# Layer 0 attention of a two-layer kernel: softmax left undivided until read-out, its inverse sums turned on TensorE, and every fourth turned tile copied by VectorE

## The chip, the core and the metric

The kernel runs on one core of a Trainium2 chip. The core has five engines that run side by side, each through its own instruction stream in order: TensorE (PE in the profile; its weight loads are listed apart as PEld), VectorE (DVE), ScalarE (ACT), GpSimd (POOL) and SyncE (SP, which issues most transfers). They meet only at semaphores: an instruction adds one when it is done, another engine waits for a count. The metric is the device time of the whole kernel in microseconds, the median of several runs; lower is better.

## The reference, cut to what matters

The whole kernel computes two layers over x of shape (4, 56, 56, 256). The change lies in layer 0, a neighbourhood attention with 8 heads: every position looks at a 7 by 7 window of keys around it. The rest (a full attention and a mixture of experts in layer 1) is untouched.

```python
q = (x @ Wq + bq).reshape(B, nh, H, W, lr) * scale      # nh = 8 heads, lr = 4
k = (x @ Wk + bk).reshape(B, nh, H, W, lr)
v = (x @ Wv + bv).reshape(B, nh, H, W, hd)              # hd = 32
...
attn = jnp.einsum('bhijc,bhikjlc->bhijkl', q, k_win)    # k_win, v_win: the 7 x 7 windows
attn = attn + bias.transpose(0, 1, 3, 2, 4)[None]
attn = jax.nn.softmax(attn.reshape(B, nh, H, W, K * K), axis=-1)
...
out = jnp.einsum('bhijkl,bhikjld->bhijd', attn, v_win)
```

## The kernel before, in words

`layer0_attend` is the second of six stages that run one after the other, each ended by a barrier over all engines. It walks over 8 iterations (`it`: 2 groups of 4 heads by 4 images) of 28 blocks (`n`: 4 row blocks by 7 column blocks). A block holds 112 queries and the 280 keys that any of them can need, for 4 heads. A head of a block has the number `m = 4 n + hh`; its tiles rotate over 16 buffers of `P`, 8 of `PTs`, 8 columns of `mx` and `rs`, 4 buffers of `sm` and 3 PSUM banks for turned tiles (`turn_bank`), so that a reuse is held back by a semaphore. The output of a block has one PSUM bank (`OUT`).

What each engine does for one block, in the order of its stream:

- TensorE: `scores` (4 matmuls, q by k, into banks 0 to 3); for the block two back `turn` (per head one matmul of the identity with itself, then three transposes of 98 columns of P into a turn bank); for the block three back `mix` (12 matmuls, turned P by v).
- VectorE: `read_out` of the block four back (PSUM to `yT`); `maxima` (per head one fused instruction that adds the bias and gives the row's extreme `mx`); for the block one back `normalise`, twice for a pair of heads: the reciprocal of the pair's row sums `rs`, then for each head one multiplication of the whole P tile in place.
- ScalarE: per head `exponential` (P = exp(mx - sm), its row sum into `rs` by a second, short record) and then `copy_turned` of the head with the same number two blocks back (the turned tile from PSUM into `PTs`).
- GpSimd: `place`, eight casts per iteration that put the next iteration's q and k where the matmuls read them; each pair of casts waits until the scores of a row block have been made, the first one also for the loads.
- SyncE: loads of the next iteration's q, k and v, the bias tables, stores of `yT`.

No planner orders this: the order is written out by hand in the `body` functions, and each engine keeps to it.

Of the kernel before, what the change touches and what calls it, by code (L numbers as in the profile page):

```python
# [18 lines left out]
TT = 112  # L19
# [393 lines left out]
def layer0_attend(nc, A, S):  # L413
# [6 lines left out]
    with ExitStack() as ctx:  # L420
# [24 lines left out]
        PTs = sb("PTs", [CHUNK, 8, 3 * TT])  # L445
        mx = sb("mx", [TT, 8])
        rs = sb("rs", [TT, 8])
        rc = sb("rc", [TT, 8])
        yT = sb("yT", [128, N])
        PS = ctx.enter_context(nc.psum_tensor("n0_ps", [128, 8, 512], F32))  # L450

# [2 lines left out]
        bias_loaded = [sem("bias_loaded%d" % k) for k in range(3)]  # L454
        v_loaded = [sem("v_loaded0"), sem("v_loaded1")]
        scored, maxed, exped, inverted = sem("scored"), sem("maxed"), sem("exped"), sem("inverted")
        normed, turned, copied = sem("normed"), sem("turned"), sem("copied")
        mixed, out_read, stored = sem("mixed"), sem("out_read"), sem("stored")

        def since(eng, semaphore, it, each, k):  # L460
# [4 lines left out]
        def turn_bank(m):  # L465

            return PT + m % 3
# [94 lines left out]
        @block.tensor  # L562
        def _(pe):
            def scores(it, n):
                rb, tc = divmod(n, COL_BLOCKS)
                if tc == 0 and rb < 3:
                    pe.wait_ge(placed, it * 8 + 4 + 2 * rb)
                since(pe, maxed, it, U, 4 * n)
                for hh in range(4):
                    rows = slice(32 * hh, 32 * hh + 16)  # L570
                    pe.matmul(PS[0:TT, hh, 0:KEYS].rearrange("p (r c) -> p r c", c=14), qp[rows, n, :],  # L571
                              kp[rows, KEY_ROW[rb]:KEY_ROW[rb] + 20, KEY_COL[tc]:KEY_COL[tc] + 14],
                              start=True, stop=True).then_inc(scored, 1)

            def turn(it, n):
                for hh in range(4):
                    m = 4 * n + hh
                    since(pe, copied, it, U, bank_free_at(m) + 1)
                    pe.matmul(PS[0:TT, turn_bank(m), 384:384 + TT], idn[:, :], idn[:, :], start=True, stop=True)  # L579
                    pe.wait_ge(normed, it * U + m + 1)  # L580
                    for c, k0 in enumerate(CHUNK_FROM):
                        last = pe.transpose(PS[0:CHUNK, turn_bank(m), TT * c:TT * c + TT], P[:, m % RP, k0:k0 + CHUNK],  # L582
                                            idn[:, :])
                    last.then_inc(turned, 1)

            def mix(it, n):
                rb, tc = divmod(n, COL_BLOCKS)
                pe.wait_ge(copied, it * U + 4 * n + 4)
                if tc == 0:
                    pe.wait_ge(v_loaded[rb % 2], it * (2 * NV) + (rb // 2 + 1) * NV)  # L590
                since(pe, out_read, it, NBLK, n)
                for c in range(3):
                    for hh in range(4):
                        last = pe.matmul(PS[32 * hh:32 * hh + 32, OUT, 0:TT], vt[:, rb % 2, tc, c, 32 * hh:32 * hh + 32],
                                         PTs[:, (4 * n + hh) % 8, TT * c:TT * c + TT], start=(c == 0), stop=(c == 2))
                last.then_inc(mixed, 1)

            def body(it, first):
                for n in range(NBLK):
                    scores(it, n)  # L600
                    if n >= 2:
                        turn(it, n - 2)
                    elif not first:
                        turn(it - 1, NBLK - 2 + n)
                    if n >= 3:
                        mix(it, n - 3)
                    elif not first:
                        mix(it - 1, NBLK - 3 + n)

            pe.wait_ge(consts, 16)  # L610
            pe.wait_ge(zeroed, 2)
            for it in range(ITS):
                body(it, it == 0)
            turn(ITS - 1, NBLK - 2)
            mix(ITS - 1, NBLK - 3)
            turn(ITS - 1, NBLK - 1)
            mix(ITS - 1, NBLK - 2)
            mix(ITS - 1, NBLK - 1)

        @block.vector  # L620
        def _(dve):
            def maxima(it, n):
                rb, tc = divmod(n, COL_BLOCKS)
                case = 3 * ROW_CASE[rb] + COL_CASE[tc]
                for hh in range(4):
                    m = 4 * n + hh
                    since(dve, exped, it, U, m - 3)
                    dve.wait_ge(scored, it * U + m + 1)
                    dve.tensor_tensor_reduce(out=sm[:, hh, :], in0=PS[0:TT, hh, 0:KEYS], in1=bias[:, hh, case, :],  # L629
                                             scale=1.0, scalar=3.0e38, op0=ALU.add, op1=ALU.min,  # L630
                                             accum_out=mx[:, m % 8:m % 8 + 1]).then_inc(maxed, 1)

            def normalise(it, n, pair):
                m = 4 * n + 2 * pair
                dve.wait_ge(exped, it * U + m + 2)
                dve.reciprocal(rc[:, m % 8:m % 8 + 2], rs[:, m % 8:m % 8 + 2]).then_inc(inverted, 1)
                dve.wait_ge(inverted, it * (U // 2) + m // 2 + 1)
                for k in (m, m + 1):
                    dve.tensor_scalar(P[:, k % RP, :], P[:, k % RP, :], rc[:, k % 8:k % 8 + 1], None, ALU.mult)\  # L639
                       .then_inc(normed, 1)  # L640

            def read_out(it, n):
                rb, tc = divmod(n, COL_BLOCKS)
                dve.wait_ge(mixed, it * NBLK + n + 1)
                if tc == 0:
                    since(dve, stored, it, 4 * 16, 16 * (rb - 3))
                dve.tensor_copy(yT[:, 14 * W * rb:14 * W * (rb + 1)].rearrange("p (i c) -> p i c", c=W)[:, :, 8 * tc:8 * tc + 8],
                                PS[:, OUT, 0:TT].rearrange("p (i s) -> p i s", s=SUB)).then_inc(out_read, 1)

            def body(it, first, fresh):  # L650
                for n in range(NBLK):
                    if fresh and n in (0, 7, 21):
                        dve.wait_ge(bias_loaded[(0, 7, 21).index(n)], (it // B + 1) * 64)
                    if n >= 4:
                        read_out(it, n - 4)
                    elif not first:
                        read_out(it - 1, NBLK - 4 + n)
                    maxima(it, n)
                    if n >= 1:
                        normalise(it, n - 1, 0)  # L660
                    elif not first:
                        normalise(it - 1, NBLK - 1, 0)
                    if n >= 1:
                        normalise(it, n - 1, 1)
                    elif not first:
                        normalise(it - 1, NBLK - 1, 1)

            dve.memset(qn[:, :, :], 0.0).then_inc(zeroed, 1)
            dve.memset(vt[0:14, :, :, 2, :], 0.0).then_inc(padded, 1)
            for it in range(ITS):  # L670
                body(it, it == 0, it % B == 0)
            for pair in range(2):
                normalise(ITS - 1, NBLK - 1, pair)
            for n in range(NBLK - 4, NBLK):
                read_out(ITS - 1, n)

        @block.scalar
        def _(act):
            def exponential(it, m):
                act.wait_ge(maxed, it * U + m + 1)  # L680
                since(act, turned, it, U, m - RP + 1)
                act.activation(P[:, m % RP, :], sm[:, m % 4, :], ACT.Exp, bias=mx[:, m % 8:m % 8 + 1], scale=-1.0,  # L682
                               accum_out=rs[:, m % 8:m % 8 + 1]).then_inc(exped, 1)

            def copy_turned(it, m):
                if m % 4 == 0:
                    since(act, mixed, it, NBLK, m // 4 - 1)
                act.wait_ge(turned, it * U + m + 1)
                act.activation(PTs[:, m % 8, :], PS[0:CHUNK, turn_bank(m), 0:3 * TT], ACT.Copy).then_inc(copied, 1)  # L689

            def body(it, first):
                for n in range(NBLK):
                    for hh in range(4):
                        exponential(it, 4 * n + hh)
                        if n >= 2:
                            copy_turned(it, 4 * n - 8 + hh)
                        elif not first:
                            copy_turned(it - 1, U + 4 * n - 8 + hh)

            for it in range(ITS):  # L700
                body(it, it == 0)
            for m in range(U - 8, U):
                copy_turned(ITS - 1, m)

    nc.clear_and_free_semaphores(sems)
    nc.all_engine_barrier()
# [1670 lines left out]
```

## Time and profile before

| what | value |
|---|---|
| time before, median of 3 runs | 7360.44 us (7349.97 to 7368.46) |
| the profiled execution, its own time | 7367.77 us |
| its span in the profile | 7365.9 us |
| mean granted TensorE clock over the span | 0.963 |
| stage of the change, first score to last read-out | about 290 to 1134 us of the span |
| busy time in 290 to 1135 us | PE 791.8, DVE 767.4, ACT 773.0, POOL 96.9 us of 845.0 |

How to read the profile: times are microseconds from the start of the span, unless a row says ns. A name such as `n_P L639` is the tile that an instruction writes and its line in the kernel; the prefix `n_` marks tiles of this stage. A merged row of the timeline (x3) is a run of like instructions, from the first start to the last end. "[0.23 <-ACT n_PTs L689]" says that the engine sat idle for so long and what ended the wait. PEclk is the clock granted to TensorE as a share of 2.4 GHz; 0.50 is 1.2 GHz. A TensorE record holds the modelled end of a matmul, so records that follow each other closely overlap.

### The profile page before, as it was taken

The page shows a single profiled execution, that of the slowest core. Times are in us where ns is not written, and L with a number is a line of the kernel's source. Part 1 is how long each engine was busy: PE and PEld are TensorE (multiplying, and loading weights), DVE is VectorE, ACT ScalarE, POOL GpSimd, SP SyncE. Part 2 cuts the span into 40 slices and gives each one's busy share as a digit, 9 for nine tenths or more (in the row PEclk, how much of TensorE's full clock was granted, in tenths as well). Part 3 has the DMA queues.
Part 4 walks back from the last instruction along what each step waited for, and adds up shares of the span by engine and source line. Part 5 has one row for each costly group of instructions (what it writes and reads, how often), then busy time and mean ns, then how long its engine had stood idle before and what let it go on. Part 6 is the DMA issues. An engine that isn't in the chain of part 4 may idle for free. (4 is left out here: it accounts for less than half of the span.)

```text
span 7365.9 us, 152034 instructions
## 1 busy us (share of the span) xinstructions
PE 6893.1 (94%) x47464; PEld 4272.0 (58%) x47464; DVE 5331.6 (72%) x12960; ACT 4100.4 (56%) x9510; POOL 3722.1 (51%) x2394
## 2 busy tenths in 40 slices
PE   8699998989999999999999999999999998639999
PEld 5477775655555555554554554555555554538888
DVE  5599995667777776776777776776776773438998
ACT  2499993215665666665566665566666665314444
POOL 5111103425665666665666665665666663345564
PEclk9799999979999999999999999999999999769999
DMA  8533326861021012012012012003002003532221
GB/s 245 131 73 84 78 64 195 256 184 25 13 48 44 12 42 48 15 43 48 13 36 56 12 29 64 13 20 73 13 12 62 4 5 96 138 94 60 64 60 33
DMA packets 385176, 479.50 MB, mean 65 GB/s; under 512 B 64032, under 2 KB 341778, under 8 KB 380407
## 3 DMA queue, kind: packets, MB, share of 16 engines
q1 hardware_dynamic: 361735, 428.76, 22.8%
q0 software_dynamic: 22640, 40.75, 1.9%
q8 instruction: 418, 6.85, 0.4%
q14 instruction: 383, 3.14, 0.1%
HBM read 300.82 MB, written 188.46 MB: 66 GB/s over the span
## 5 line engine op out<-in xcount | busy, mean ns | idle before, releaser
L1434 DVE TENSOR_REDUCE a_tops<-a_ps 128x1 f32<-128x448 f32 x5600 | 3091.4, 615 | 1163.7 <-PE a_ps L1330 1141.2
L1564 POOL TENSOR_TENSOR a_added<-a_P 128x896 f32<-128x896 f32 x1344 | 2801.7, 2105 | 1781.8 <-ACT a_P L1540 1781.8
L1540 ACT ACTIVATE a_P<-a_ps 128x448 f32<-128x448 f32 (+1 forms) x5600 | 2657.6, 547 | 1810.4 <-PE a_ps L1403 1788.2
L1403 PE MATMUL a_ps<-a_qp,a_kp 98*128 98x448 f32 (+1 forms) x5600 | 2189.0, 396 | 34.5 <-ACT a_P L1540 23.1
L1330 PE MATMUL a_ps<-a_kp,a_qp 96*128 96x448 f32 x4704 | 1746.7, 381 | 0.6
L1403 PEld LDWEIGHTS a_ps<-a_qp,a_kp 98*128 98x128 f32 (+1 forms) x5600 | 1039.9, 187 | 1181.5 <-ACT a_P L1540 579.7
L1356 PE MATMUL a_ps<-a_P,a_vt 128*32 128x448 f32 (+1 forms) x11200 | 1329.1, 546 | 0.0
L1330 PEld LDWEIGHTS a_ps<-a_kp,a_qp 96*128 96x128 f32 x4704 | 881.0, 187 | 234.8 <-DVE a_tops L1434 145.3
L1372 PE MATMUL a_ps<-a_added,a_ones 128*32 128x448 f32 x5376 | 646.0, 552 | 0.0
L1356 PEld LDWEIGHTS a_ps<-a_P,a_vt 128*32 128x32 f32 (+1 forms) x11200 | 289.4, 109 | 512.2 <-issue 385.9
L682 ACT ACTIVATE n_P<-n_sm,n_mx 112x280 f32<-112x280 f32 x896 | 467.9, 522 | 103.6 <-DVE n_mx L629 103.4
L582 PE MATMUL n_ps<-n_idn,n_P 112*98 112x112 f32 x2688 | 418.8, 266 | 6.8 <-DVE n_P L639 6.8
L579 PE MATMUL n_ps<-n_idn 112*112 112x112 f32 x1792 | 371.4, 290 | 38.1 <-ACT n_PTs L689 33.7
L689 ACT ACTIVATE n_PTs<-n_ps 98x336 f32<-98x336 f32 x896 | 391.8, 438 | 5.0 <-PE n_ps L582 4.5
L629 DVE CUSTOM_DVE_ANT_0 n_sm<-n_ps,n_bias 112x280 f32<-112x280 f32 x896 | 348.9, 446 | 61.8 <-PE n_ps L571 38.1
L546 POOL CAST n_qp<-n_qn 128x784 fp32r<-128x784 f32 x32 | 52.5, 1641 | 674.3 <-PE n_ps L571 342.8
L2160 ACT ACTIVATE e_h<-e_ps,e_b 128x512 f32<-128x512 f32 (+1 forms) x256 | 172.8, 675 | 324.9 <-PE e_ps L2120 279.6
L639 DVE TENSOR_SCALAR n_P<-n_P,n_rc 112x280 f32<-112x280 f32 x896 | 334.8, 416 | 16.0
L579 PEld LDWEIGHTS n_ps<-n_idn 112*112 112x112 f32 x1792 | 253.5, 182 | 116.5 <-ACT n_PTs L689 104.4
L2133 PE MATMUL e_ps<-e_w2h,e_hTh 128*128 128x256 f32 (+1 forms) x1024 | 299.4, 292 | 18.2 <-DVE e_widest L2249 10.4
L582 PEld LDWEIGHTS n_ps<-n_idn,n_P 112*98 112x98 f32 x2688 | 298.4, 132 | 12.7 <-DVE n_P L639 9.2
L2071 POOL DMA_INDIRECT result<-e_yf,e_tok x128 | 139.4, 1089 | 312.9 <-DVE e_yf L2268 278.4
(199 smaller groups left out, 7944.0 us busy)
## 6 DMA issues: line engine op xcount, KB each, us to landing
a_qp<-scratch_q SPq DMA_DIRECT2D x168, 224.0 KB, 3.8
a_hk<-scratch_k SPq DMA_DIRECT2D x84, 392.0 KB, 6.3
a_kp<-scratch_k SPq DMA_DIRECT2D x96, 320.0 KB, 5.0
scratch_t<-o_ts SPq DMA_DIRECT2D x56, 448.0 KB, 4.2
n_vt<-scratch_vw SPq DMA_DIRECT2D x64, 343.0 KB
e_w<-in_w SPq DMA_DIRECT2D x16, 1024.0 KB
scratch_vw<-p_vs SPq DMA_DIRECT2D x56, 224.0 KB
scratch_y0T<-n_yT SPq DMA_DIRECT2D x32, 392.0 KB
```

Source lines behind the costliest of these rows:

```text
L579: pe.matmul(PS[0:TT, turn_bank(m), 384:384 + TT], idn[:, :], idn[:, :], start=True, stop=True)
L582: last = pe.transpose(PS[0:CHUNK, turn_bank(m), TT * c:TT * c + TT], P[:, m % RP, k0:k0 + CHUNK], idn[:, :])
L629: dve.tensor_tensor_reduce(out=sm[:, hh, :], in0=PS[0:TT, hh, 0:KEYS], in1=bias[:, hh, case, :], scale=1.0, scalar=3.0e38, op0=ALU.add, op ...
L682: act.activation(P[:, m % RP, :], sm[:, m % 4, :], ACT.Exp, bias=mx[:, m % 8:m % 8 + 1], scale=-1.0, accum_out=rs[:, m % 8:m % 8 + 1]).the ...
L689: act.activation(PTs[:, m % 8, :], PS[0:CHUNK, turn_bank(m), 0:3 * TT], ACT.Copy).then_inc(copied, 1)
L1330: pe.matmul(PS[0:rows, MAX + i % MAXES, 0:GW], left, right, start=True, stop=True).then_inc(keyed, 1)
L1356: last = pe.matmul(PS[HD * hh:HD * hh + HD, MIX, 0:GW], vt[0:rows, t, HD * hh:HD * hh + HD], P[0:rows, (2 * n + hh // 2) % (2 * RING), hh ...
L1372: last = pe.matmul(PS[HD * hh:HD * hh + HD, SUM, 0:GW], ones[:, :], added2[:, (2 * (PAIRS * j + u) + hh // 2) % 6, hh % 2, :], start=(u == ...
L1403: pe.matmul(PS[0:rows_of(t), i_s % 3, 0:GW], kp[0:98, hh, 128 * t:128 * t + rows_of(t)], qp[0:98, hh, GW * j:GW * j + GW], start=True, sto ...
L1434: dve.tensor_reduce(tops[0:rows_of(t), slot, k:k + 1], PS[0:rows_of(t), bank, 0:GW], AX_X, ALU.max).then_inc(topped, 1)
L1540: act.activation(P[0:rows_of(t), (2 * n + pair) % (2 * RING), hh % 2, :], PS[0:rows_of(t), (4 * n + hh) % 3, 0:GW], ACT.Exp).then_inc(expe ...
L1564: pool.tensor_tensor(added2[:, a % 6, :, :], P[:, (2 * n + pair) % (2 * RING), :, :], P[:, (2 * n + 2 + pair) % (2 * RING), :, :], ALU.add ...
```

## The change

P is no longer divided. `invert` on VectorE takes the reciprocal of a block's four row sums in one instruction and copies each inverse over 32 columns of a tile `wide` (112 by 128). `mix` ends with a transpose of `wide` into the output bank beside the output, so that the inverse sums stand in the output's layout. `read_out` copies them to `scales` and multiplies them in while it moves the output from PSUM to `yT`. The turned tile of the last head of each block is copied by VectorE (`copy_last`, for the block three back) instead of ScalarE. `turn` is split into two pairs of heads, with `mix` of the block three back between them. In VectorE's slot the order becomes `copy_last`, `read_out`, `invert` of the block one back, `maxima`.

```diff
--- before.py
+++ after.py
@@ -445,7 +445,9 @@
         PTs = sb("PTs", [CHUNK, 8, 3 * TT])
         mx = sb("mx", [TT, 8])
         rs = sb("rs", [TT, 8])
-        rc = sb("rc", [TT, 8])
+        rc = sb("rc", [TT, 2, 4])
+        wide = sb("wide", [TT, 4, 128])
+        scales = sb("scales", [128, TT])
         yT = sb("yT", [128, N])
         PS = ctx.enter_context(nc.psum_tensor("n0_ps", [128, 8, 512], F32))
 
@@ -454,7 +456,8 @@
         bias_loaded = [sem("bias_loaded%d" % k) for k in range(3)]
         v_loaded = [sem("v_loaded0"), sem("v_loaded1")]
         scored, maxed, exped, inverted = sem("scored"), sem("maxed"), sem("exped"), sem("inverted")
-        normed, turned, copied = sem("normed"), sem("turned"), sem("copied")
+        widened, turned = sem("widened"), sem("turned")
+        copied, last_copied, scales_read = sem("copied"), sem("last_copied"), sem("scales_read")
         mixed, out_read, stored = sem("mixed"), sem("out_read"), sem("stored")
 
         def since(eng, semaphore, it, each, k):
@@ -572,12 +575,17 @@
                               kp[rows, KEY_ROW[rb]:KEY_ROW[rb] + 20, KEY_COL[tc]:KEY_COL[tc] + 14],
                               start=True, stop=True).then_inc(scored, 1)
 
-            def turn(it, n):
-                for hh in range(4):
+            def turn(it, n, pair):
+                for hh in (2 * pair, 2 * pair + 1):
                     m = 4 * n + hh
-                    since(pe, copied, it, U, bank_free_at(m) + 1)
+                    held = it * U + bank_free_at(m)
+                    if held >= 0:
+                        if held % 4 == 3:
+                            pe.wait_ge(last_copied, held // 4 + 1)
+                        else:
+                            pe.wait_ge(copied, 3 * (held // 4) + held % 4 + 1)
                     pe.matmul(PS[0:TT, turn_bank(m), 384:384 + TT], idn[:, :], idn[:, :], start=True, stop=True)
-                    pe.wait_ge(normed, it * U + m + 1)
+                    pe.wait_ge(exped, it * U + m + 1)
                     for c, k0 in enumerate(CHUNK_FROM):
                         last = pe.transpose(PS[0:CHUNK, turn_bank(m), TT * c:TT * c + TT], P[:, m % RP, k0:k0 + CHUNK],
                                             idn[:, :])
@@ -585,7 +593,8 @@
 
             def mix(it, n):
                 rb, tc = divmod(n, COL_BLOCKS)
-                pe.wait_ge(copied, it * U + 4 * n + 4)
+                pe.wait_ge(copied, 3 * (it * NBLK + n + 1))
+                pe.wait_ge(last_copied, it * NBLK + n + 1)
                 if tc == 0:
                     pe.wait_ge(v_loaded[rb % 2], it * (2 * NV) + (rb // 2 + 1) * NV)
                 since(pe, out_read, it, NBLK, n)
@@ -593,28 +602,35 @@
                     for hh in range(4):
                         last = pe.matmul(PS[32 * hh:32 * hh + 32, OUT, 0:TT], vt[:, rb % 2, tc, c, 32 * hh:32 * hh + 32],
                                          PTs[:, (4 * n + hh) % 8, TT * c:TT * c + TT], start=(c == 0), stop=(c == 2))
-                last.then_inc(mixed, 1)
+                pe.wait_ge(widened, it * NBLK + n + 1)
+                pe.transpose(PS[:, OUT, 128:128 + TT], wide[:, n % 4, :], idn[:, :]).then_inc(mixed, 1)
 
             def body(it, first):
                 for n in range(NBLK):
                     scores(it, n)
                     if n >= 2:
-                        turn(it, n - 2)
+                        turn(it, n - 2, 0)
                     elif not first:
-                        turn(it - 1, NBLK - 2 + n)
+                        turn(it - 1, NBLK - 2 + n, 0)
                     if n >= 3:
                         mix(it, n - 3)
                     elif not first:
                         mix(it - 1, NBLK - 3 + n)
+                    if n >= 2:
+                        turn(it, n - 2, 1)
+                    elif not first:
+                        turn(it - 1, NBLK - 2 + n, 1)
 
             pe.wait_ge(consts, 16)
             pe.wait_ge(zeroed, 2)
             for it in range(ITS):
                 body(it, it == 0)
-            turn(ITS - 1, NBLK - 2)
+            turn(ITS - 1, NBLK - 2, 0)
             mix(ITS - 1, NBLK - 3)
-            turn(ITS - 1, NBLK - 1)
+            turn(ITS - 1, NBLK - 2, 1)
+            turn(ITS - 1, NBLK - 1, 0)
             mix(ITS - 1, NBLK - 2)
+            turn(ITS - 1, NBLK - 1, 1)
             mix(ITS - 1, NBLK - 1)
 
         @block.vector
@@ -630,49 +646,63 @@
                                              scale=1.0, scalar=3.0e38, op0=ALU.add, op1=ALU.min,
                                              accum_out=mx[:, m % 8:m % 8 + 1]).then_inc(maxed, 1)
 
-            def normalise(it, n, pair):
-                m = 4 * n + 2 * pair
-                dve.wait_ge(exped, it * U + m + 2)
-                dve.reciprocal(rc[:, m % 8:m % 8 + 2], rs[:, m % 8:m % 8 + 2]).then_inc(inverted, 1)
-                dve.wait_ge(inverted, it * (U // 2) + m // 2 + 1)
-                for k in (m, m + 1):
-                    dve.tensor_scalar(P[:, k % RP, :], P[:, k % RP, :], rc[:, k % 8:k % 8 + 1], None, ALU.mult)\
-                       .then_inc(normed, 1)
+            def invert(it, n):
+
+                dve.wait_ge(exped, it * U + 4 * n + 4)
+                dve.reciprocal(rc[:, n % 2, :], rs[:, 4 * (n % 2):4 * (n % 2) + 4]).then_inc(inverted, 1)
+                dve.wait_ge(inverted, it * NBLK + n + 1)
+                since(dve, mixed, it, NBLK, n - 3)
+                dve.tensor_copy(wide[:, n % 4, :].rearrange("p (h d) -> p h d", h=4),
+                                rc[:, n % 2, :].unsqueeze(2).to_broadcast([TT, 4, 32])).then_inc(widened, 1)
+
+            def copy_last(it, n):
+
+                m = 4 * n + 3
+                dve.wait_ge(turned, it * U + m + 1)
+                since(dve, mixed, it, NBLK, n - 1)
+                dve.tensor_copy(PTs[:, m % 8, :], PS[0:CHUNK, turn_bank(m), 0:3 * TT]).then_inc(last_copied, 1)
 
             def read_out(it, n):
                 rb, tc = divmod(n, COL_BLOCKS)
                 dve.wait_ge(mixed, it * NBLK + n + 1)
+                dve.tensor_copy(scales[:, :], PS[:, OUT, 128:128 + TT]).then_inc(scales_read, 1)
                 if tc == 0:
                     since(dve, stored, it, 4 * 16, 16 * (rb - 3))
-                dve.tensor_copy(yT[:, 14 * W * rb:14 * W * (rb + 1)].rearrange("p (i c) -> p i c", c=W)[:, :, 8 * tc:8 * tc + 8],
-                                PS[:, OUT, 0:TT].rearrange("p (i s) -> p i s", s=SUB)).then_inc(out_read, 1)
+                dve.wait_ge(scales_read, it * NBLK + n + 1)
+                dve.tensor_tensor(yT[:, 14 * W * rb:14 * W * (rb + 1)].rearrange("p (i c) -> p i c", c=W)[:, :, 8 * tc:8 * tc + 8],
+                                  PS[:, OUT, 0:TT].rearrange("p (i s) -> p i s", s=SUB),
+                                  scales[:, :].rearrange("p (i s) -> p i s", s=SUB), ALU.mult).then_inc(out_read, 1)
 
             def body(it, first, fresh):
                 for n in range(NBLK):
                     if fresh and n in (0, 7, 21):
                         dve.wait_ge(bias_loaded[(0, 7, 21).index(n)], (it // B + 1) * 64)
+                    if n >= 3:
+                        copy_last(it, n - 3)
+                    elif not first:
+                        copy_last(it - 1, NBLK - 3 + n)
                     if n >= 4:
                         read_out(it, n - 4)
                     elif not first:
                         read_out(it - 1, NBLK - 4 + n)
+                    if n >= 1:
+                        invert(it, n - 1)
+                    elif not first:
+                        invert(it - 1, NBLK - 1)
                     maxima(it, n)
-                    if n >= 1:
-                        normalise(it, n - 1, 0)
-                    elif not first:
-                        normalise(it - 1, NBLK - 1, 0)
-                    if n >= 1:
-                        normalise(it, n - 1, 1)
-                    elif not first:
-                        normalise(it - 1, NBLK - 1, 1)
 
             dve.memset(qn[:, :, :], 0.0).then_inc(zeroed, 1)
             dve.memset(vt[0:14, :, :, 2, :], 0.0).then_inc(padded, 1)
             for it in range(ITS):
                 body(it, it == 0, it % B == 0)
-            for pair in range(2):
-                normalise(ITS - 1, NBLK - 1, pair)
-            for n in range(NBLK - 4, NBLK):
-                read_out(ITS - 1, n)
+            copy_last(ITS - 1, NBLK - 3)
+            read_out(ITS - 1, NBLK - 4)
+            invert(ITS - 1, NBLK - 1)
+            copy_last(ITS - 1, NBLK - 2)
+            read_out(ITS - 1, NBLK - 3)
+            copy_last(ITS - 1, NBLK - 1)
+            read_out(ITS - 1, NBLK - 2)
+            read_out(ITS - 1, NBLK - 1)
 
         @block.scalar
         def _(act):
@@ -692,6 +722,8 @@
                 for n in range(NBLK):
                     for hh in range(4):
                         exponential(it, 4 * n + hh)
+                        if hh == 3:
+                            continue
                         if n >= 2:
                             copy_turned(it, 4 * n - 8 + hh)
                         elif not first:
@@ -700,7 +732,8 @@
             for it in range(ITS):
                 body(it, it == 0)
             for m in range(U - 8, U):
-                copy_turned(ITS - 1, m)
+                if m % 4 < 3:
+                    copy_turned(ITS - 1, m)
 
     nc.clear_and_free_semaphores(sems)
     nc.all_engine_barrier()
```

## Rows read from the trace of the kernel before

**Rows 1.** List of the stage's PSUM instructions: ns min/median/max, first and last start.

```profile
L571 PE MATMUL n_ps<-n_kp,n_qp x896: 385/390/572, 289.8 to 1123.2; 16*112 16x280 f32 x180
L647 DVE COPY n_yT<-n_ps x224: 260/275/276, 303.6 to 1133.9; 128x112 f32<-128x112 f32 x112
```

**Rows 2.** Timeline of one steady block: start us, us, engine line op.

```profile
700.45 0.40 PE L571 MATMUL n_ps<-n_kp,n_qp 16*112 16x280 f32 x4
...
702.33 0.52 ACT L682 ACTIVATE n_P<-n_sm,n_mx 112x280 f32<-112x280 f32 x1
...
702.46 0.16 DVE L636 RECIPROCAL n_rc<-n_rs 112x2 f32<-112x2 f32 x1
...
702.48 0.45 PE L579 MATMUL n_ps<-n_idn 112*112 112x112 f32 x2
702.66 0.64 DVE L639 TENSOR_SCALAR n_P<-n_P,n_rc 112x280 f32<-112x280 f32 x2
...
702.75 0.19 ACT L682 ACTIVATION_READ_ACCUMULATOR n_P<-n_sm,n_mx 112x1 f32 x1
702.77 0.45 PE L582 MATMUL n_ps<-n_idn,n_P 112*98 112x112 f32 x3
702.84 0.44 ACT L689 ACTIVATE n_PTs<-n_ps 98x336 f32<-98x336 f32 x1
...
703.15 0.78 PE L594 MATMUL n_ps<-n_PTs,n_vt 98*32 98x112 f32 x24
703.17 0.52 ACT L682 ACTIVATE n_P<-n_sm,n_mx 112x280 f32<-112x280 f32 x1
703.21 0.16 DVE L636 RECIPROCAL n_rc<-n_rs 112x2 f32<-112x2 f32 x1
...
703.86 0.40 PE L571 MATMUL n_ps<-n_kp,n_qp 16*112 16x280 f32 x4
...
704.39 0.45 DVE L629 CUSTOM_DVE_ANT_0 n_sm<-n_ps,n_bias 112x280 f32<-112x280 f32 x1
```

**Rows 3.** Timeline of the stage's first block, where ScalarE stands waiting.

```profile
290.50 0.45 DVE L629 CUSTOM_DVE_ANT_0 n_sm<-n_ps,n_bias 112x280 f32<-112x280 f32 x1 [35.74 <-PE n_ps L571]
...
291.00 0.53 ACT L682 ACTIVATE n_P<-n_sm,n_mx 112x280 f32<-112x280 f32 x1 [40.21 <-DVE n_mx L629]
```

**Rows 4.** Timeline of the stage's end: the last exponential and the last reciprocal.

```profile
1126.80 0.53 ACT L682 ACTIVATE n_P<-n_sm,n_mx 112x280 f32<-112x280 f32 x1
...
1127.50 0.16 DVE L636 RECIPROCAL n_rc<-n_rs 112x2 f32<-112x2 f32 x1
```

**Rows 5.** Timeline around a pair of GpSimd's casts.

```profile
387.37 1.64 POOL L546 CAST n_qp<-n_qn 128x784 fp32r<-128x784 f32 x1 [21.80 <-PE n_ps L571]
...
388.95 2.26 POOL L549 CAST n_kp<-n_kn 128x1120 fp32r<-128x1120 f32 x1
389.03 2.62 DVE L639 TENSOR_SCALAR n_P<-n_P,n_rc 112x280 f32<-112x280 f32 x2
```

**Rows 6.** The waits of the stage: total us, times, longest us.

```profile
PE n_ps L579 <- issue: 3.3, 1, 3.3
PE n_ps L594 <- issue: 3.1, 1, 3.1
```

**Rows 7.** Timeline after the first of these stops: TensorE's scores of two blocks.

```profile
427.35 0.58 PE L571 MATMUL n_ps<-n_kp,n_qp 16*112 16x280 f32 x4
...
433.07 0.40 PE L571 MATMUL n_ps<-n_kp,n_qp 16*112 16x280 f32 x4
```

**Rows 8.** Busy time by stretch: its us, then each engine (records), PEclk, DMA share, GB/s.

```profile
387.00:393.00 6.00, 5.47 (x67) 4.22 (x63) 5.80 (x19) 4.36 (x17) 3.84 (x2) 1.00 0.00 0
341.00:344.20 3.20, 2.10 (x37) 1.48 (x36) 3.00 (x16) 2.96 (x11) 0.00 (x0) 1.00 0.01 3
344.20:347.60 3.40, 3.40 (x20) 3.27 (x19) 2.96 (x14) 3.40 (x13) 0.00 (x0) 0.50 0.02 7
...
426.20:433.00 6.80, 6.80 (x72) 5.73 (x70) 3.27 (x15) 4.24 (x13) 0.00 (x0) 0.50 0.45 63
```

## The prediction, made before the change was run

> **What bounds the kernel now.** I read the stage of the change alone, since the other five stages keep their instructions and start only at barriers. First the list of its PSUM instructions, for its length: the 224 read-outs run from 303.6 to 1133.9 us, so 223 steps take 830.3 us, 3.72 us each [rows 1]. Then the timeline of a quiet stretch, for the pace of one block: the scores of two blocks in a row start at 700.45 and 703.86, 3.41 us apart [rows 2]. In that block ScalarE starts an exponential every 0.84 us (702.33, 703.17) with a copy of a turned tile between; four times 0.84 is 3.36 us of the 3.41. ScalarE sets the pace, and it can, because nothing it needs comes late: VectorE begins the maxima of the next block (704.39) while ScalarE still works on the block before. What the reader should see is why: in VectorE's slot `normalise` of the block one back stands behind `maxima`, so VectorE never stops for the exponentials that are being made.
>
> 223 steps at 3.41 us would be 760 us. The other 70 us are disturbances, of two kinds. A VectorE multiplication of P that meets one of GpSimd's casts is held until the cast ends: a pair that takes 0.64 us [rows 2] took 2.62 us against a cast of 2.26 [rows 5]. And TensorE twice issued nothing for 3.1 to 3.3 us [rows 6], after which its clock was at the 1.2 GHz level (0.50) and one block took 433.07 - 427.35 = 5.72 us [rows 7, 8].
>
> **The change, part by part.** Removed from VectorE per block: four multiplications, about 0.275 us each (703.21 - 702.66 is two of them), and one of two reciprocals. Removed from ScalarE: one copy of 0.44 us; it would then need three steps of 0.84 us and one exponential of 0.51 us (702.84 - 702.33), 3.03 us. Both engines have less to do. But the order has changed as well, and I cost that first.
>
> The new slot of VectorE is `copy_last`, `read_out`, `invert` of the block one back, `maxima`. `invert` waits for all four exponentials of the block one back. Behind it on VectorE stand this block's maxima; and ScalarE's next instruction after those four exponentials is the first exponential of this block, which waits for the first maximum. ScalarE's fourth slot no longer has a copy that could fill the gap. So one closed circle remains, in which only one of the two engines works at a time:
>
> - first to fourth exponential, copies between: 3 x 0.84 = 2.52 us [rows 2];
> - start of the fourth until its row sum can be read. The sum's record starts 0.42 after and takes 0.19 [rows 2], so 0.61 with no hand-off; at the end of the stage a reciprocal that needed the last sum started 0.70 after that exponential, VectorE having just come free [rows 4]. Bounds 0.61 and 0.70; I take the middle, 0.66;
> - reciprocal to the instruction that needs it: 0.20 (702.46 to 702.66) [rows 2]; not under the reciprocal's own 0.16. Four columns instead of two change little against a record this short;
> - the copy into `wide`, 128 elements a row, which no row shows: between the reciprocal's 0.16 for 2 elements and the multiplication's 0.275 for 280 [rows 2]. A straight line between them gives 0.21, which I take;
> - start of the first maximum to start of the exponential that waited for it: 0.50 [rows 3].
>
> The sum is 2.52 + 0.66 + 0.20 + 0.21 + 0.50 = 4.09 us per block, 0.68 above 3.41; over 223 steps +152 us. With all low ends (0.61, 0.16, 0.16) it is 3.95, +120 us; with all high ends (0.70, 0.20, 0.275) 4.20, +176 us.
>
> The price of the copy can also be taken from the Trainium skill, "VectorE: DVE Perf Modes", the section on the TRN2 errata: a table charges an SBUF-to-SBUF instruction 58 cycles plus its elements over the mode's factor, which for 128 elements at factor two and 0.96 GHz is an estimate of 0.13 us and would make the total 18 us less. The same line would give the 280-element multiplication 0.21 us where the trace shows 0.275, so here the rows decide.
>
> The other additions lie beside this circle. `copy_last` (336 elements from PSUM) is costed from the maximum's 0.45 us for 280 and the read-out's 0.275 for 112 [rows 1, 2]: 0.51 us. The copy of the scales is another 0.28, and the multiplication that takes the read-out's place some 0.30. They run while ScalarE makes the four exponentials. They hang on a second circle: the first exponential (0.51 until its copy starts), the copy 0.44, TensorE's last turn of the block, whose bank that copy frees (702.48 to 702.77 + 0.45, so 0.74) [rows 2], then 0.51 + 0.28 + 0.30, reciprocal 0.20, `wide` 0.21, maximum 0.50: 3.69 us, and with three hand-offs of at most 0.09 (the 0.70 less 0.61) 3.96. It stays under 4.09, so these cost nothing; without that cover each 0.1 us is 22 us. TensorE gains one transpose a block (three take 0.45) and the splitting of `turn` adds two waits, one before the block's second turn and one before its last; its block of 3.41 us already contained its waits and now has 0.68 us more room. SyncE's streams and their loads are as before.
>
> What goes away: of the 70 us of disturbances the two stops account for about 2 x (3.2 + 5.72 - 3.41) = 11 us, and I leave these. The other 59 are VectorE held by casts. Afterwards only the short copy into `wide` is of the held kind (SBUF to SBUF, one input), one in a block instead of four. 28 pairs of casts fall into the stage. A pair starts when a block's scores are done, by the circle some 2 us before the first exponential, so the first cast (1.64) ends some 0.3 us after `wide` would start. 28 x 0.3 = 8, with the pairs that start at a load's landing about 12 us; the bounds are none and a whole cast each time, 28 x 1.64 = 46. So 59 becomes 12: -47 us.
>
> Together +152 - 47 = **+105 us**. The profiled execution took 7367.77 us, which the sum takes to 7473; it stands 7 us above the median of the runs shown, 7360.44, so for the median I say **7465 us**. The likeliest case's own range is +50 (120, all 70 us of disturbances gone) to +176 (nothing gained from the casts): 7410 to 7536.
>
> **The rivals.** First, the other side: VectorE's work is what sets the pace, and less of it lets the block shrink to ScalarE's 3.03 us. For it speaks that VectorE was busy for 767 of the stage's 845 us and loses about half a microsecond. It would be 223 x 0.38 + 47 = 132 us faster, 7228 us. It decides if the way from the fourth exponential back to the first costs under 3.41 - 2.52 = 0.89 us. The row sum alone needs 0.61 and the maximum 0.50 [rows 2, 3], 1.11 together, so I see no way to it; 4 in 100, for a wait that I have misread.
>
> Second, TensorE's clock falls in this stage. For it speaks that TensorE waits more in each block, and that the clock does fall here when TensorE is kept waiting: from 341.0 to 344.2 us it stood idle for 1.1 us, and from 344.2 to 347.6 the granted clock was 0.50, the 1.2 GHz level [rows 8]. Against it: from 387 to 393 us it stood idle for 0.5 us in six and the clock stayed at 1.00 [rows 8], and I expect two short waits a block, not one long one. If the clock were at 1.2 GHz throughout, TensorE's 5.72 us [rows 7] would be the block: 223 x 2.31 - 47 = +468, 7828 us; with half the blocks so, about 7650. 6 in 100.
>
> Third, the second circle binds, should `copy_last` or the chained read-out be slower than the rows suggest: 0.3 us above 3.96 makes 4.26 us, +190 - 47 = +143, 7503 us, inside the range.
>
> **How the numbers follow.** The likeliest case with the third rival has 90 in 100. A measurement of this kernel can tell about 0.3%, 22 us. The low end, +50, lies above that, and I leave 2 in 100 for its going under. So slower 0.94 (88 and the clock's 6), same 0.02, faster 0.04. The range for 8 in 10 is the likeliest one's, a little widened for the two circles' unknown hand-offs: 7405 to 7545.
>
> **What would show it.** In the profile after: scores, or read-outs, 4.0 to 4.2 us apart in quiet stretches; ScalarE idle about 1 us before the first exponential of each block and only there, released by VectorE's maximum; VectorE idle before the reciprocal, released by ScalarE's exponential; the `wide` copy with a record that is sometimes longer than a microsecond, next to a cast; the granted clock near 0.96 or above. The prediction is wrong if quiet blocks stay at or under 3.4 us, if VectorE waits for TensorE's turned tiles instead, or if TensorE's clock is at 0.50 over long parts of the stage.

## The result, and the profile after

The changed kernel takes 7446.8 us (median of 6 runs, 7443.08 to 7460.13), the kernel before 7351.04 us (6 runs): a ratio of 1.0133, 95% interval 1.0116 to 1.0149, +96 us where +105 was forecast. The profiled execution took 7449.78 us, with a span of 7448.0.

The list of the stage's PSUM instructions after (ns min/median/max, first and last start) answers to [rows 1]; the last read-out is now the multiplication:

```profile
L574 PE MATMUL n_ps<-n_kp,n_qp x896: 385/390/572, 289.8 to 1212.4; 16*112 16x280 f32 x180
...
L672 DVE TENSOR_TENSOR n_yT<-n_ps,n_scales x224: 274/275/276, 308.7 to 1225.9; 128x112 f32<-128x112 f32 x112
```

The 223 steps from first to last read-out take 1225.9 - 308.7 = 917.2 us against 830.3. The timeline of a quiet block answers to [rows 2]:

```profile
703.27 0.53 ACT L712 ACTIVATE n_P<-n_sm,n_mx 112x280 f32<-112x280 f32 x1 [0.87 <-DVE n_mx L645]
...
704.13 0.52 ACT L712 ACTIVATE n_P<-n_sm,n_mx 112x280 f32<-112x280 f32 x1
...
704.95 0.40 PE L574 MATMUL n_ps<-n_kp,n_qp 16*112 16x280 f32 x4
704.97 0.52 ACT L712 ACTIVATE n_P<-n_sm,n_mx 112x280 f32<-112x280 f32 x1
705.05 0.51 DVE L663 COPY n_PTs<-n_ps 98x336 f32<-98x336 f32 x1 [0.71 <-PE n_ps L590]
...
705.48 0.27 DVE L668 COPY n_scales<-n_ps 128x112 f32<-128x112 f32 x1
...
705.78 0.27 DVE L672 TENSOR_TENSOR n_yT<-n_ps,n_scales 128x112 f32<-128x112 f32 x1
705.81 0.52 ACT L712 ACTIVATE n_P<-n_sm,n_mx 112x280 f32<-112x280 f32 x1
...
706.46 0.18 DVE L652 RECIPROCAL n_rc<-n_rs 112x4 f32<-112x4 f32 x1 [0.41 <-ACT n_P L712]
...
706.67 0.23 DVE L655 COPY n_wide<-n_rc 112x128 f32<-112x128 f32 x1
706.82 0.44 DVE L645 CUSTOM_DVE_ANT_0 n_sm<-n_ps,n_bias 112x280 f32<-112x280 f32 x1
...
707.30 0.53 ACT L712 ACTIVATE n_P<-n_sm,n_mx 112x280 f32<-112x280 f32 x1 [0.87 <-DVE n_mx L645]
...
708.98 0.40 PE L574 MATMUL n_ps<-n_kp,n_qp 16*112 16x280 f32 x4
```

The scores are 4.03 us apart. The circle can be walked in these rows: four exponentials (703.27, 704.13, 704.97, 705.81), the reciprocal that waited 0.41 us for the last of them (706.46), the copy into `wide` (706.67), the first maximum (706.82), and the next block's first exponential, ahead of which ScalarE stood idle for 0.87 us (707.30). Between, the last head's tile is copied (705.05), and the scales and the multiplication follow; they are done while the exponentials run. The list of waits for the stage (us in total, times, longest) shows the same two engines waiting for each other in almost every one of 224 blocks; the middle row is VectorE's wait for the turned tile, ahead of the one for the exponential:

```profile
ACT n_P L712 <- DVE n_mx L645: 255.5, 224, 40.5
DVE n_PTs L663 <- PE n_ps L590: 171.6, 219, 3.3
...
DVE n_rc L652 <- ACT n_P L712: 87.8, 217, 1.1
```

A cast of GpSimd now holds one short copy where it held multiplications before [rows 5]. Timeline of a block with a cast:

```profile
717.60 1.62 POOL L549 CAST n_qp<-n_qn 128x784 fp32r<-128x784 f32 x1 [25.32 <-PE n_ps L574]
...
718.77 0.54 DVE L655 COPY n_wide<-n_rc 112x128 f32<-112x128 f32 x1
...
719.71 0.53 ACT L712 ACTIVATE n_P<-n_sm,n_mx 112x280 f32<-112x280 f32 x1 [1.19 <-DVE n_mx L645]
```

The copy into `wide` took 0.54 us instead of 0.23 and ended 0.09 us after the cast, and ScalarE's gap grew from 0.87 to 1.19. In the trace 25 of these copies are held, 12.6 us over their usual time in all; before, 38 multiplications were held for 47.7 us.

TensorE's granted clock fell less often than before. These are the stage before, the stage after, and a quiet stretch after (stretch, PE, PEld, DVE, ACT, POOL busy, PEclk, DMA share, GB/s; compare [rows 8]):

```profile
290.00:1134.00 844.00, 791.83 (x10752) 631.10 (x10752) 767.20 (x3360) 772.98 (x2688) 96.93 (x60) 0.96 0.36 76
290.00:1226.00 936.00, 876.18 (x10976) 644.29 (x10976) 649.63 (x2912) 708.45 (x2464) 95.48 (x60) 0.98 0.31 69
...
341.00:361.00 20.00, 18.88 (x244) 13.75 (x242) 14.48 (x65) 15.30 (x55) 3.19 (x2) 1.00 0.05 12
```

In the stage after, the clock was at 0.50, the 1.2 GHz level, for 24 us in three stretches; before, for 58 us in ten. TensorE's stops without a wait are still there; the longest came just after 1010 us:

```profile
1016.11 0.58 PE L574 MATMUL n_ps<-n_kp,n_qp 16*112 16x280 f32 x4 [4.18 <-issue]
```

### The profile page after: what moved, and what is told of

Its sections match the earlier page's. It is cut to its first block and busy times, and to the rows that moved or that the text cites. A ratio compares the mean times of both kernels' runs of the same rounds, so it can differ in the third digit from the quotient of the medians.

```text
span 7448.0 us, 152278 instructions
## 1 busy us (share of the span) xinstructions
PE 6965.8 (94%) x47688; PEld 4275.9 (57%) x47688; DVE 5213.5 (70%) x12512; ACT 4034.3 (54%) x9286; POOL 3720.1 (50%) x2394
## 5 line engine op out<-in xcount | busy, mean ns | idle before, releaser
L2166 PE MATMUL e_ps<-e_w2h,e_hTh 128*128 128x256 f32 (+1 forms) x1024 | 298.9, 292 | 18.2 <-DVE e_widest L2282 10.2
L719 ACT ACTIVATE n_PTs<-n_ps 98x336 f32<-98x336 f32 x672 | 291.2, 433 | 8.9 <-PE n_ps L590 8.9
L2166 PE MATMUL e_ps<-e_w2h,e_hTl 128*128 128x256 f32 (+1 forms) x1024 | 289.8, 283 | 0.3 <-issue 0.3
```

The source lines that it names most:

```text
L2166: last = pe.matmul(PS[0:size(t), 5 + t % 2, 0:C], a[:, f, at], b[:, p, f, :], start=(f == 0 and k == 0), stop=(f == FB - 1 and k == 2))
```

## The experiments

Theory one is the closed circle: four exponentials on ScalarE, then inverse, `wide` and first maximum on VectorE, each waiting for the other. Theory two, its rival, is that the new work sets the pace: the copy of the last head with its wait for TensorE's turned tile, the scales, the multiplication. Ratios are to the kernel before, measured beside each; its medians there were 7358.57 us for the first four and 7352.41 for the rest.

**The inverse behind the maxima.**

```diff
+                    maxima(it, n)
                     if n >= 1:
                         invert(it, n - 1)
                     elif not first:
                         invert(it - 1, NBLK - 1)
-                    maxima(it, n)
```

> The changed kernel with one thing moved: in VectorE's slot the inverse of the block one back comes behind this block's maxima instead of ahead of them. Theory one, the closed circle between ScalarE's four exponentials and VectorE's inverse and first maximum sets the 4.03 us: the circle is opened, and the next limit is TensorE's own stream, the 3.41 us of before less its 0.17 us of waiting plus one transpose (0.16), so 3.40 us a block (3.3 to 3.5). 223 x 0.63 = 140 us faster than the changed kernel, about 7305 us, and some 45 us faster than the kernel before, whose holds by GpSimd's casts stay away. Theory two, the new work on VectorE (copy of the last head, scales, multiplication) with its wait for TensorE's turned tile sets it: the same work stays in the same slot, 4.0 us a block, 7445 us.

Measured: 7323.27 us, ratio 0.9952 (0.9938 to 0.9965): by the medians 124 us faster than the changed kernel (133 by the two ratios), and faster than the kernel before. Timeline of a block:

```profile
572.46 0.40 PE L574 MATMUL n_ps<-n_kp,n_qp 16*112 16x280 f32 x4
...
573.96 0.53 ACT L712 ACTIVATE n_P<-n_sm,n_mx 112x280 f32<-112x280 f32 x1 [0.24 <-DVE n_mx L645]
...
574.95 0.17 DVE L652 RECIPROCAL n_rc<-n_rs 112x4 f32<-112x4 f32 x1
...
575.16 0.23 DVE L655 COPY n_wide<-n_rc 112x128 f32<-112x128 f32 x1
...
575.87 0.40 PE L574 MATMUL n_ps<-n_kp,n_qp 16*112 16x280 f32 x4
```

The scores are 3.41 us apart. The reciprocal starts at 574.95, right behind the maxima and with no wait ahead of it: the sums that it needs are long there. ScalarE still waits, 0.24 us. The engine that never stops is TensorE (the same columns as above):

```profile
570.00:577.00 7.00, 7.00 (x103) 5.73 (x102) 5.69 (x28) 6.50 (x24) 0.00 (x0) 1.00 0.09 23
```

Theory one is confirmed, theory two refuted: with all the new work in place, moving one call gave back the whole 0.62 us per block. TensorE, busy for 18.88 of 20 us in the quiet stretch after the change, did not set 4.03 either, since the same matmuls fit in 3.41 here. The total came out 18 us above the expected 7305, because the disturbances did not stay as small as in the changed kernel: 917.2 - 223 x 4.03 = 18 us there, 44 us here, with 27 held copies (29 us) in this trace.

**The kernel before with the wait alone.**

```diff
+                    since(dve, exped, it, U, 4 * n)
                     maxima(it, n)
```

> The kernel before with one added wait and nothing else: ahead of a block's maxima VectorE waits for the four exponentials of the block one back. Theory one: the order alone costs. 3 x 0.85 from the first to the fourth exponential, 0.65 until its sum can be read, 0.50 from the first maximum to the next exponential: 3.70 us a block against 3.41, 223 x 0.29 = 63 us slower than before, about 7415 us, ScalarE's fourth copy lying in the gap. Theory two, the new work costs: no new work here, so 3.41 us a block and the time of before within 0.3%.

Measured: 7391.10 us, ratio 1.0048 (1.0032 to 1.0063), +33 us. Timeline of a block:

```profile
641.45 0.40 PE L571 MATMUL n_ps<-n_kp,n_qp 16*112 16x280 f32 x4
...
642.25 0.45 DVE L629 CUSTOM_DVE_ANT_0 n_sm<-n_ps,n_bias 112x280 f32<-112x280 f32 x1 [0.39 <-ACT n_P L683]
...
642.74 0.53 ACT L683 ACTIVATE n_P<-n_sm,n_mx 112x280 f32<-112x280 f32 x1 [0.19 <-DVE n_mx L629]
...
645.13 0.40 PE L571 MATMUL n_ps<-n_kp,n_qp 16*112 16x280 f32 x4
```

The maxima wait 0.39 us for the exponential, and blocks are 3.68 us apart, as theory one expected (3.70). So the order alone lengthens the block, in a kernel that has none of the new work. The total is half of what was expected, since 223 x 0.27 = 60 us more were met by 31 us less of disturbances (68 us before, 37 here, beyond 223 times the read-outs' median distance of 3.42 and 3.68); the held multiplications fell from 47.7 to 35.5 us in all. That is part of it; the rest stays open.

**The copy into `wide` twice.**

```diff
+                dve.tensor_copy(spare[:, :].rearrange("p (h d) -> p h d", h=4),
+                                rc[:, n % 2, :].unsqueeze(2).to_broadcast([TT, 4, 32]))
                 since(dve, mixed, it, NBLK, n - 3)
                 dve.tensor_copy(wide[:, n % 4, :].rearrange("p (h d) -> p h d", h=4),
```

> The changed kernel with the copy of the inverses over 32 columns made twice, the first time into a spare tile. Theory one: it lies in the circle, so every block grows by its step, 0.15 to 0.23 us: 4.18 to 4.26 us, 33 to 51 us slower than the changed kernel, about 7490 us. Theory two: it lies in the 0.4 us or more that VectorE has over, 4.03 us and no change.

Measured: 7532.56 us, ratio 1.0243 (1.0228 to 1.0259), 86 us above the changed kernel. Timeline, first at a cast, then in a quiet block:

```profile
412.52 2.21 POOL L553 CAST n_kp<-n_kn 128x1120 fp32r<-128x1120 f32 x1
412.59 2.23 DVE L658 COPY n_wide<-n_rc 112x128 f32<-112x128 f32 x1
...
418.41 0.18 DVE L653 RECIPROCAL n_rc<-n_rs 112x4 f32<-112x4 f32 x1 [0.41 <-ACT n_P L715]
...
418.62 0.23 DVE L655 COPY n_spare<-n_rc 112x128 f32<-112x128 f32 x1
...
418.76 0.22 DVE L658 COPY n_wide<-n_rc 112x128 f32<-112x128 f32 x1
418.90 0.44 DVE L646 CUSTOM_DVE_ANT_0 n_sm<-n_ps,n_bias 112x280 f32<-112x280 f32 x1
```

In the quiet block the second copy starts 0.14 us after the first, and the median distance of two read-outs grew by the same 0.14, to 4.17 us: nothing absorbs it. That is 31 us. Of the other 55 us the first two rows show the larger part: next to nearly every pair of casts the second copy meets the second cast and is held for all of it, here 2.23 us. The held copies add up to 46.6 us against 12.6, 34 us more. What is left goes with TensorE's clock, whose mean was 0.959 against 0.966; how much each took was not measured apart. I had counted the copy's own step alone.

**The copy of the scales twice.**

```diff
+                dve.tensor_copy(spare[:, :], PS[:, OUT, 128:128 + TT])
                 dve.tensor_copy(scales[:, :], PS[:, OUT, 128:128 + TT]).then_inc(scales_read, 1)
```

> The changed kernel with the copy of the scales out of PSUM made twice, the first time into a spare tile. It is a longer instruction than the copy into wide, 0.27 us against 0.23. Theory one: it lies outside the circle, where VectorE waits 0.41 us for the last exponential; 0.30 us more fits, 4.03 us a block and no change beyond 0.3%. Theory two: it lies in the chain that sets the pace, 4.33 us a block, 67 us slower than the changed kernel.

Measured: 7449.25 us, ratio 1.0118 (1.0102 to 1.0134), as the changed kernel. Timeline of a block:

```profile
702.26 0.40 PE L575 MATMUL n_ps<-n_kp,n_qp 16*112 16x280 f32 x4
...
706.29 0.40 PE L575 MATMUL n_ps<-n_kp,n_qp 16*112 16x280 f32 x4
...
706.82 0.27 DVE L669 COPY n_spare<-n_ps 128x112 f32<-128x112 f32 x1
...
707.00 0.27 DVE L670 COPY n_scales<-n_ps 128x112 f32<-128x112 f32 x1
...
707.80 0.18 DVE L653 RECIPROCAL n_rc<-n_rs 112x4 f32<-112x4 f32 x1 [0.22 <-ACT n_P L714]
```

The block is still 4.03 us. The extra copy took a step of 0.18 us, and about this (0.19) is gone from VectorE's wait ahead of the reciprocal, 0.22 us instead of 0.41. A longer instruction than the one doubled before, on the same engine, cost nothing; this is what lying outside the circle means.

**ScalarE copies every head.**

```diff
                     for hh in range(4):
                         exponential(it, 4 * n + hh)
-                        if hh == 3:
-                            continue
...
-                    if n >= 3:
-                        copy_last(it, n - 3)
...
-                act.activation(PTs[:, m % 8, :], PS[0:CHUNK, turn_bank(m), 0:3 * TT], ACT.Copy).then_inc(copied, 1)
+                act.activation(PTs[:, m % 8, :], PS[0:CHUNK, turn_bank(m), 0:3 * TT], ACT.Copy).then_inc(last_copied if m % 4 == 3 else copied, 1)
```

> The changed kernel with one part undone: ScalarE copies the turned tile of the last head too, right after the fourth exponential, and VectorE copies none. Theory one (the closed circle): ScalarE stands idle for 0.87 us just there, the copy's step of 0.33 us lies in that gap, VectorE only waits longer ahead of the reciprocal: 4.03 us a block and the changed kernel's time within 0.3%. Theory two (VectorE's new work or its wait for TensorE's turned tile sets the pace): 0.43 us of it is gone, 3.6 us a block, 223 x 0.43 = 96 us faster than the changed kernel.

Measured: 7445.47 us, ratio 1.0133 (1.0116 to 1.0149), the changed kernel's time. Timeline of a block:

```profile
701.69 0.40 PE L574 MATMUL n_ps<-n_kp,n_qp 16*112 16x280 f32 x4
...
705.72 0.40 PE L574 MATMUL n_ps<-n_kp,n_qp 16*112 16x280 f32 x4
...
706.58 0.53 ACT L705 ACTIVATE n_P<-n_sm,n_mx 112x280 f32<-112x280 f32 x1
...
707.09 0.45 ACT L712 ACTIVATE n_PTs<-n_ps 98x336 f32<-98x336 f32 x1
707.23 0.18 DVE L652 RECIPROCAL n_rc<-n_rs 112x4 f32<-112x4 f32 x1 [1.62 <-ACT n_P L705]
...
708.07 0.53 ACT L705 ACTIVATE n_P<-n_sm,n_mx 112x280 f32<-112x280 f32 x1 [0.54 <-DVE n_mx L645]
```

The fourth copy (707.09) lies in the gap, which shrinks from 0.87 to 0.54 us, while VectorE's wait ahead of the reciprocal grows from 0.41 to 1.62. The block stays at 4.03. So moving the last head's copy to VectorE was worth nothing in either direction.

**Behind the circle: TensorE's stream.** With the inverse behind the maxima the block is 3.41 us, as before the change, and two runs asked what holds it there. Both leave out matmuls of the identity with itself, whose result nobody reads.

```diff
-                    pe.matmul(PS[0:TT, turn_bank(m), 384:384 + TT], idn[:, :], idn[:, :], start=True, stop=True)
```

> The kernel with the inverse behind the maxima, and besides without the matmul of the identity with itself that TensorE makes ahead of each turned tile; its result is read by nobody. Theory A, that TensorE's stream sets the 3.41 us there: four matmuls of some 0.19 us less, TensorE 2.65 us a block, and the next limit is the way from the first exponential over the turned tile and VectorE's copy back to it, about 3.1 us: 223 x 0.31 = 69 us faster than that kernel, about 7255 us. Theory B, that these matmuls keep TensorE's clock up and the transposes don't: the granted clock in the stage falls to 0.5 over long parts, the block becomes some 4.3 us, about 7520 us. Theory C, that another engine sets the 3.41 us: no change, 7323 us.

```diff
+                    if hh % 2 == 0:
+                        pe.matmul(PS[0:TT, turn_bank(m), 384:384 + TT], idn[:, :], idn[:, :], start=True, stop=True)
-                    pe.matmul(PS[0:TT, turn_bank(m), 384:384 + TT], idn[:, :], idn[:, :], start=True, stop=True)
```

> The same with the identity's matmul kept for the first head of each pair and left out for the second. Theory A: two of four matmuls less, TensorE 3.03 us a block, so 3.1 to 3.3 us, 25 to 69 us faster than with all of them. Theory B: the clock falls in part of the stage, a gain smaller than that or a loss. Theory C: no change.

Measured without any: 7343.91 us, ratio 0.9984 (0.9963 to 1.0005), its ten runs spread from 7290 to 7376 us. Both A and B are in the trace. Stretches, and scores in the first of them:

```profile
437.00:449.00 12.00, 12.00 (x116) 8.87 (x116) 8.33 (x39) 8.39 (x30) 0.00 (x0) 0.50 0.01 2
600.00:640.00 40.00, 35.76 (x528) 24.63 (x526) 36.10 (x168) 39.46 (x142) 6.13 (x4) 1.00 0.62 133
```

```profile
441.46 0.58 PE L574 MATMUL n_ps<-n_kp,n_qp 16*112 16x280 f32 x4
...
446.03 0.58 PE L574 MATMUL n_ps<-n_kp,n_qp 16*112 16x280 f32 x4
```

The trace is of the fastest of the ten. Where the clock is at 1.00 blocks have a median of 3.11 us, so TensorE's stream did set 3.41. But from 437 to 449 us it worked without a pause at 0.50, the 1.2 GHz level, 4.57 us a block; the lower level began in a stop of 3.9 us after 425 us and lasted until about 450. The run with the highest mean clock (0.957) was the fastest, that with the lowest (0.936) the slowest.

Measured with half of them: **7280.22 us, ratio 0.9905 (0.9885 to 0.9925)**, the fastest of all kernels here, 72 us below the kernel before. Scores:

```profile
597.97 0.40 PE L574 MATMUL n_ps<-n_kp,n_qp 16*112 16x280 f32 x4
...
601.25 0.40 PE L574 MATMUL n_ps<-n_kp,n_qp 16*112 16x280 f32 x4
...
604.34 0.40 PE L574 MATMUL n_ps<-n_kp,n_qp 16*112 16x280 f32 x4
```

These two blocks take 3.28 and 3.09 us; the median of all is 3.28, inside the expected 3.1 to 3.3, and the 43 us below the kernel with all four lie inside the expected 25 to 69. Theory A holds. The mean granted clock of its runs is 0.961 to 0.964, against 0.964 to 0.966 with all four matmuls and 0.936 to 0.957 with none, so theory B holds in part as well. But the clock did not come back sooner after a stop. A stretch of this kernel:

```profile
887.40:907.90 20.50, 20.21 (x173) 16.06 (x173) 8.66 (x39) 11.75 (x40) 2.88 (x2) 0.50 0.55 106
```

It stayed at 0.50 for 20.5 us while TensorE was busy for 20.2 of them. The trace with half of the matmuls has four such stretches of 10.2 to 20.5 us, 58 us in all; the one without any has ten of 6.8 to 23.9, 123 us. What differs is how often the clock fell: without any, six of the ten falls came after stops of only 0.8 to 1.0 us, while with half every fall came after a stop of 1.6 us or more, though its trace has ten stops of 0.8 to 1.1 us. That is one trace of each.

## Why the prediction was right, point by point

The direction, the mechanism of the pace and the total held: +105 us was forecast, +96 measured, 7446.8 within 7405 to 7545. One price was off, and one term was right in its sum but not in what it was made of. Step by step:

- **The circle.** 4.03 us against 4.09 predicted. Exponentials 2.54 (2.52), last exponential to reciprocal 0.65 (0.66), reciprocal to `wide` 0.21 (0.20), `wide` to first maximum 0.15 (0.21), maximum to exponential 0.48 (0.50). Over 223 steps 138 us instead of 152.
- **The step that missed** is the copy into `wide`, the one price that no row showed. I drew a line between a 2-element and a 280-element record and took 0.21; it was 0.15, below the range's low end of 0.16, which is 13 of the 14 us by which the circle was too dear; the other four steps miss by 0.02 or less and nearly cancel. The estimate from the Trainium skill, "VectorE: DVE Perf Modes", the section on the TRN2 errata, 0.13 us, lay closer to this step of 0.15, though the copy's own record lasted 0.23.
- **The casts.** 59 us were to become 12; the held copies add up to 12.6 us, 25 of them; in 20 of these the copy lost 0.3 us, as foreseen, and five lasted over 1 us. But the 59 was a remainder, what 70 us left after two stops, and the held multiplications before add up to 47.7. Holds thus fell by 35 us and not by 47. The other disturbances, which were to stay at 11 us, fell by some 16, from 22 to 6, while the clock was low for 24 us instead of 58. That the sum came out near the forecast, 70 to 18 where I had left 23, is in part luck. How far the low stretches before were themselves brought on by the holds stays open.
- **What lies beside.** The last head's copy, scales and multiplication cost nothing, with 0.41 us to spare; I had feared as little as 0.13. VectorE also waits 0.71 us a block for TensorE's turned tile. I had named that as a sign of being wrong if it came instead of the wait ahead of the reciprocal; it came beside it and is the larger of the two, but with that wait and its copy taken away, as when ScalarE copies every head, the block stays at 4.03. The third rival, the second circle, is refuted by the doubled scales and by ScalarE's copies.
- **The other rivals.** VectorE's lesser work did not set the pace, as long as the wait stood ahead of the maxima. The half microsecond that it was to lose does not follow from the prices given, which come to 0.24 us a block (1.26 removed, 1.02 added); its busy time did fall by 0.53 (767.2 to 649.6 us), of which 0.16 is held time. TensorE's clock stayed at 1.00 in quiet stretches with waits in each block, and its mean over the stage rose from 0.96 to 0.98.
- **Left out.** The first read-out comes 5 us later than before (308.7 against 303.6) [rows 1], which I had not counted. On the other side the unchanged stages took 10 us less in the profiled execution after (82 us on the span, 92 on the end of the stage). So the two traces differ by 82 us where the medians differ by 96; the kernel before alone varies by 31 us between its runs.

## What to carry to other kernels

In a stream that is executed in order, a wait costs what is queued behind it: look for the instruction that the awaited engine needs next, and see that it is issued ahead of the wait, as moving one call did here (124 us). Taking work from two busy engines gains nothing if the same edit lets them wait for each other in turn; add up the way once around before counting the work removed. Doubling one instruction on the suspected way and one beside it tells a closed circle from a full engine in two runs.

## What the runs showed of the hardware

- The copy into `wide`, from SBUF to SBUF on VectorE, is held until GpSimd's running cast ends: 0.54 us instead of 0.23 when it met the first cast of a pair near its end, and 2.23 us when it met the second at its start (2.21 us). The 25 held copies of the changed kernel all end 0.08 to 0.09 us after a cast. A second such copy in a block raised the held time from 12.6 to 46.6 us.
- After a stop, TensorE's granted clock could stay at 0.50 although TensorE was busy: for 12.0 of 12.0 us in a stretch without the identity's matmuls, and for 20.2 of 20.5 us with one of them for every two heads. The matmuls went with fewer falls (ten without any, four with half) and a higher mean (0.936 to 0.957 against 0.961 to 0.964), not with a faster return. I had not expected the clock to stay at the lower level while TensorE worked throughout.
